# Experts: residual loaded behind the weights, factors stored in 16-byte pieces and read with a stride

**Trace summary.** One profiled execution on the slowest core, in us unless ns is written; L12 is line 12 of the kernel. 1 busy time (PEld: TensorE's weight loads), 2 busy tenths in 40 slices (PEclk: granted clock), 3 DMA queues, 4 the chain that ended last, 5 costly groups with the idle time before them and its releaser, 6 DMA issues.

```text
span 634.0 us, 9665 instructions
## 1 busy us (share of the span) xinstructions
PE 612.2 (97%) x3004; PEld 510.9 (81%) x3004; DVE 479.7 (76%) x904; ACT 384.1 (61%) x664; POOL 301.1 (48%) x359
## 2 busy tenths in 40 slices
PE   7999999999999999999999999999999999999993
PEld 7877888878888878888878878888877878887882
DVE  5879957978767978677978787978594858576756
ACT  4783617681727582636575236677866786968661
POOL 4872904874115874016762022674462546362422
PEclk9999999999999999999999999999998999999998
DMA  8103002012002021001033134456656475875302
GB/s 265 58 1 100 2 0 68 1 37 96 3 0 68 1 70 63 0 0 66 0 122 110 18 102 70 161 57 193 78 180 82 159 85 170 119 146 159 102 1 99
DMA packets 45250, 49.32 MB, mean 78 GB/s; under 512 B 6432, under 2 KB 40992, under 8 KB 45216
## 3 DMA queue, kind: packets, MB, share of 16 engines
q1 hardware_dynamic: 44512, 47.97, 30.2%
q10 hardware_dynamic: 704, 0.93, 0.6%
HBM read 40.10 MB, written 8.80 MB: 77 GB/s over the span
## 4 chain that ended last, share of the span: by engine, by line
PE 71%; DMA 8%; POOL 7%; ACT 5%; DVE 5%; issue 3%; SPq 1%; POOLq 0%; ACTq 0%; DVEq 0%
PE A L59 14%; PE A L61 14%; PE A L60 14%; PE W L59 10%; PE W L61 9%; PE W L60 9%; DMA out<-xr 4%; DMA ratio_row<-ratios 3%; POOL xr L692 1%; DMA xin<-in_x 1%; PE W L1624 1%; POOL e L673 1%; DVE h_lo L1463 1%; DVE xraw L1422 1%; ACT l L985 1%
## 5 line engine op out<-in xcount | busy, mean ns | idle before, releaser
L842 ACT ACTIVATE kn_hi<-W 128x512 fp32r<-128x512 f32 x64 | 38.2, 596 | 109.7 <-DVE W L1288 109.4
L59 PE MATMUL A<-kn_hi,v_lo 128*128 128x512 f32 x256 | 99.9, 390 | 0.0
L61 PE MATMUL A<-kn_hi,v_hi 128*128 128x512 f32 x256 | 99.7, 390 | 0.0
L60 PE MATMUL A<-kn_lo,v_hi 128*128 128x512 f32 x256 | 99.7, 390 | 0.0
L1463 DVE TENSOR_TENSOR h_lo<-h,h_hi 128x512 fp32r<-128x512 f32 x64 | 48.1, 760 | 48.0 <-ACT h L1015 48.0
L1014 ACT ACTIVATE h_hi<-A,b1c 128x512 fp32r<-128x512 f32 x64 | 44.4, 693 | 43.4 <-PE A L61 38.2
L1283 DVE SCALAR_TENSOR_TENSOR kt<-W,bias 128x512 f32<-128x512 f32 x64 | 43.9, 686 | 31.5 <-PE W L61 31.2
L697 POOL TENSOR_TENSOR w_lo<-w_raw,w_hi 128x512 fp32r<-128x512 f32 x32 | 46.3, 1451 | 39.4 <-ACT w_hi L1041 39.3
L1274 DVE TENSOR_TENSOR kn_lo<-W,kn_hi 128x512 fp32r<-128x512 f32 x64 | 43.9, 686 | 17.5 <-ACT kn_hi L842 16.4
L59 PEld LDWEIGHTS A<-kn_hi,v_lo 128*128 128x128 f32 x256 | 48.0, 188 | 10.8 <-issue 0.6
L61 PEld LDWEIGHTS A<-kn_hi,v_hi 128*128 128x128 f32 x256 | 48.1, 188 | 10.2
(11 more groups left out here) (226 smaller groups left out, 1724.1 us busy)
## 6 DMA issues: line engine op xcount, KB each, us to landing
w_raw<-in_w SPq DMA_DIRECT2D x16, 1024.0 KB, 8.1
xres<-in_x SPq DMA_DIRECT2D x8, 512.0 KB, 3.6
x_dram<-xres SPq DMA_DIRECT2D x8, 512.0 KB, 3.0
xf<-x_dram SPq DMA_DIRECT2D x16, 256.0 KB, 4.6
xr<-x_dram SPq DMA_DIRECT2D x16, 256.0 KB, 2.9
out<-xr SPq DMA_DIRECT2D x14, 256.0 KB
xin<-in_x SPq DMA_DIRECT2D x3, 1024.0 KB, 5.8
ratio_row<-ratios SPq DMA_DIRECT2D x8, 256.0 KB, 5.1
```

The source lines that it names most:

```text
L59: nc.tensor.matmul(out, w_lo, x_hi, start=start, stop=False)
L60: nc.tensor.matmul(out, w_hi, x_lo, start=False, stop=False)
L61: return nc.tensor.matmul(out, w_hi, x_hi, start=False, stop=stop)
L842: nc.scalar.activation(kn_hi[:, n % KR, :], W[n % 2][:, :], ACT.Copy).then_inc(kn_hi_ready, 1)
```

**Starting point.**

- median of 3 runs: 636.18 us (632.4, 636.18, 637.37)
- the profiled execution: 635.78 us, span 634.0 us
- TensorE matmul busy: 612.2 us, 97%
- VectorE, ScalarE, GpSimd busy: 479.7, 384.1, 301.1 us
- moved by DMA: 49.32 MB, 78 GB/s over the span
- DMA packets, of them under 512 B: 45250, 6432

**Task.**

```python
x = x + layernorm(attention(layernorm(x)))
x = x + layernorm(ffn(layernorm(x)))
# ffn(x), over N = 4096 tokens, D = 256, DFF = 1024, E = 8
x_attn = layernorm(x_flat, ln_g, ln_b) @ attn_w + attn_b + x_flat
g = x_attn.reshape(2, E, 256, D)                 # each expert gets 2 x 256 tokens by position
h = gelu(einsum('metd,edf->metf', g, w1) + b1)
y = einsum('metf,efd->metd', h, w2) + b2
out = gelu(y @ next_w + next_b)
```

**Modification.** SyncE's sequence in the experts is reordered. Before, an iteration issued x, w1, w2, the store of the factors, the store of the result, the load of the residual (which waits for that store to have landed), and the load of the factors' row. After, the iteration begins with the load of the factors' row, then come x, w1, w2, the residual of expert e-1, and the two stores. The residual is thus issued after the weights, and its wait for the result's store stands behind them. The factors lie in DRAM in the order (p t) instead of (t p): a partition's four floats make one piece of 16 bytes instead of four of 4 bytes. VectorE reads the row with a stride of four floats in exchange.

```diff
-        ratios_v = ratios.rearrange("(t p) -> p t", p=P)
+        ratios_v = ratios.rearrange("(p t) -> p t", t=TH)
...
-                with nc.allow_non_contiguous_dma(reason="512 floats, one for each token"):
-                    sp.dma_start(ratios_v, ratio[:, :, 0]).then_inc(ratio_stored, 16)
+                sp.dma_start(ratios_v, ratio[:, :, 0]).then_inc(ratio_stored, 16)
...
             load_w2(1)
             store_ratio(2)
             store_half(1)
-            load_residual(0)
             load_ratio(2)
-            sp.wait_ge(x2_stored, 32 * B)
             load_x(3)
             load_w1(2)
             load_w2(2)
+            load_residual(0)
             store_ratio(3)
             store(0)
-            load_residual(1)
-            load_ratio(3)
+            sp.wait_ge(x2_stored, 32 * B)
             with sp.Fori(2, NX - 2) as e:
+                load_ratio(e + 1)
                 load_x(e + 2)
                 load_w1(e + 1)
                 load_w2(e + 1)
+                load_residual(e - 1)
                 store_ratio(e + 2)
                 store(e - 1)
-                load_residual(e)
-                load_ratio(e + 2)
+            load_ratio(NX - 1)
             load_w1(NX - 1)
             load_w2(NX - 1)
+            load_residual(NX - 3)
             store(NX - 3)
             load_residual(NX - 2)
             store(NX - 2)
...
-                nc.vector.tensor_tensor(xa[:, k, :], turn_bank(e, k)[:, :], ratio_row[:, :], ALU.mult
+                nc.vector.tensor_tensor(xa[:, k, :].rearrange("d (t p) -> d t p", p=P),
+                                        turn_bank(e, k)[:, :].rearrange("d (t p) -> d t p", p=P),
+                                        ratio_row[:, :].rearrange("d (p t) -> d t p", t=TH), ALU.mult
                                         ).then_inc(x4T_ready, 1)
```

**Estimate beforehand.** TensorE was taken to set the pace in the experts. Ending one meeting was worth 2.4 + 1.6 = 4 us, of which 3 us were taken off the median as runs scatter: 633 us, range 629 to 637.5 us.

**Outcome.** About level: a run takes 0.36% less time than it did.

| | before | changed |
|---|---|---|
| median | 634.36 us (629.87 to 641.53, 20 runs) | 632.06 us (631.40 to 633.77, 20 runs) |
| profiled execution | 635.78 us, span 634.0 us | 633.77 us, span 632.0 us |
| DMA packets under 512 B | 6432 | 3361 |

The ratio is 0.9964, with a 95% interval of 0.9947 to 0.9981: 2.3 us less. What stands out more is the scatter. The runs of the kernel before spread over almost 12 us, those of the changed kernel over 2.4 us. The profiled execution of the changed kernel is its slowest run; the one of before lies 1.4 us above its median, so single spans are not subtracted here.

What follows compares the result with a forecast made beforehand.

Steps and rivals of the forecast that it cites:

- the order: SyncE's transfers in the experts: without residual and row ahead, weights land some 3 us sooner, ending one loss of 4 us.
- the strided read: VectorE's product with the row of factors: reading the row with a stride should cost the same 0.68 us.
- the meeting of two instructions: At 470 us, late weights make xa_lo meet GpSimd's addition: TensorE waits 2.4 us, lower clock costs 1.6 us more.
- the 9 us of the result's store: Ahead of the row and weights in each expert: taking it out from there is worth little by itself.
- TensorE set the pace: In the eight experts: TensorE sets the pace, having waited 9 us in all from 330 us to the end.
- The residual behind 2 MB of weights: In the experts: it lands about 15 us after the last weight split, against 17.6 us when needed.
- The bad case: New transfer times make GpSimd's addition meet xa_lo in three experts, 2.4 + 1.6 us each, against one now: 644 us.

**Why the time came out as predicted, and by another way.**

The prediction was 633 us in a range of 629 to 637.5 us; 632.06 us was measured. The sum came near, but two of its steps missed, both in the direction of too good a time, and a term that it put at nothing, the size of the pieces, made up for both: the order gained nothing instead of some 4 us, the strided read cost 3.1 us instead of nothing, and the pieces gained 5.5 us. That the sum came out near is luck. The forecast also started from 636.18 us, the median of three runs, and took off 3 us; over twenty runs the kernel before had 634.36 us, and 2.3 us came off.

**The main cause is the size of the pieces.** With the old order of transfers, the factors stored in 16-byte pieces and their row read plainly, the kernel took 628.76 us against 634.29 us for the kernel before beside it (ratio 0.9913, 0.9881 to 0.9944): 5.5 us less. The strided read that the pieces call for gives 3.1 us back: the full change took 631.83 us in the same comparison. That leaves 2.5 us, and 2.3 us was measured at first (634.36 to 632.06 us). The prediction had no term for the pieces. (Their size, their number and their DRAM addresses changed together and were not tried apart.) The size of their gain depends on how the kernel before happens to run: in another group, on another chip, that kernel had a median of 631.84 us, the new order with 16-byte pieces and a plain read took 628.46 us (ratio 0.9943, 0.9920 to 0.9966), and with the stride, in the old order, nothing was left of the gain (631.86 us, ratio 0.9995, 0.9972 to 1.0017).

**The step that failed first: the order was to bring the gain.** The prediction said that with no residual and no row ahead of them the weights would land some 3 us sooner, and that this would end the meeting of two instructions: GpSimd's addition of the residual and VectorE's xa_lo, the low part of the experts' input, for which TensorE waits. With the new order and 4-byte pieces the kernel took 632.61 us against 631.84 us (ratio 0.9999, 0.9968 to 1.0029), still scattered over 4 us and with a pair of xa_lo of 3.64 us, though the weights were in time there. With the pieces changed, the order made no difference either: 628.46 us with the new order and a plain read, 628.76 us with the old one; read with the stride, 631.86 us in the old order and 631.83 us in the new. Each of these four scattered over 1.2 us or less, so they can be set side by side, though the two of a pair ran at different times.

**What was read wrongly.** The prediction took the 9 us of the result's store as a given that the order could get around. They came from what was queued just ahead of it: the store of 2 KB of factors in 512 pieces of 4 bytes. With 128 pieces of 16 bytes the result's store lands in 2.3 or 2.4 us, in either order. The pieces themselves take little: in the kernel before, their packets took 4.0 us in all, spread over sixteen DMA engines, against 1.2 us with 16-byte pieces. But the 544 packets of the result's store behind them took 128 us instead of 25 us. Over the whole kernel the packets took 30.2% of the engines' time before and 23.8% after, with 47.97 MB moved in both. The Trainium skill, in "DMA: Bandwidth & Descriptors", section "Why small descriptors are slow (HBM only)", names a fixed overhead per packet and 32 bytes of metadata for each operation. By that rule small pieces cost time of their own. The trace agrees with that in direction only (4.0 us against 1.2 us); the loss lies in the packets of 1 KB behind them.

**What the small pieces cost is luck, not a constant.** While the store behind them is out, what needs a transfer can come late, and whether TensorE feels it differs from run to run: of 35 runs of the kernel before, 33 scattered over 628.83 to 636.49 us, and two took 638.3 and 638.4 us. Its fastest run came within 0.4 us of the 628.46 us of the kernel with 16-byte pieces and a plain read beside it, whose runs scattered over 1.1 us. The profiles caught several forms of one lateness: the weights late on ScalarE (1.80 us), GpSimd's addition taking its turn ahead of xa_lo (4.59 us for a pair that otherwise takes 1.47 us), and, in two other kernels with 4-byte pieces, pauses of ScalarE (3.77 and 1.50 us), of VectorE (2.46 or 2.47 us, four times) and of GpSimd (2.41 us) whose end the profile puts down to no engine and no transfer. Every one of them lies in a stretch in which the result's store was still out. One guess is that the engines' own instruction loads were held up behind the pieces. The traces do not bear it out: while these pauses lasted, they record no packet on the queues that load instructions. What the engines waited for stays open. The meeting at 471.6 us, on which the prediction built its whole gain, was real, in the one profile taken of that kernel. These are windows of 2 us of the kernel before (the busy times of TensorE, its weight loads, VectorE, ScalarE and GpSimd, then the granted clock, the DMA share and GB/s; the share sums the times of the packets that start in a window, so it can exceed 1):

```profile
474.00:476.00 2.00, 0.04 (x1) 0.00 (x0) 2.00 (x2) 0.78 (x2) 1.66 (x1) 1.00 0.77 139
...
478.00:480.00 2.00, 2.00 (x6) 1.58 (x5) 0.13 (x1) 0.64 (x2) 0.00 (x0) 0.50 1.17 8
```

TensorE stood idle from 474 us while VectorE was still at xa_lo, and then ran at half its clock, the lower of its two levels. But keeping the two instructions apart, and changing nothing else, left the kernel at 632.13 us against 631.84 us. It was one form among several. On the meeting the Trainium skill, "SBUF — State Buffer", section "SBUF: two separate sides", says that VectorE with two SBUF inputs and a GpSimd instruction that reads SBUF lock the shared port for a whole instruction and the loser waits. The trace agrees: the addition ran from 471.59 for 2.40 us, and the first xa_lo beside it took 2.92 us. The second took 1.75 us beside GpSimd's next instruction (from 473.95 for 1.71 us). In the next expert the addition starts at 505.40, just as xa_lo ends.

**The step that failed second: the strided read was to cost the same 0.68 us.** It takes 1.06 us at a stride of 16 bytes, 0.76 us more for the pair. That was not hidden: the split h_lo stands right behind it on VectorE, and TensorE waits 0.3 us for it once in each of six experts. The experts are 29.47 us apart with the strided read and 28.88 us with the plain one; 0.59 us in each of six experts make 3.5 us, close to the 3.1 and 3.4 us between the medians. The wait makes up half of the 0.59 us; the other half was not traced. Whether the view with three dimensions has a part beside the stride was not tried. The same page of the Trainium skill, section "Door 1: The DMA port swizzle (why `[64,N]` ≈ `[32,N]`)", describes SBUF lines of 16 bytes that want two accesses each for full rate. A stride of 16 bytes makes one access in each line, and the 1.06 us against 0.68 us agree with that. The same note counts a stride of 4 fp32 values as free; here that stride was not free, and the measurement decides.

**What held.** TensorE set the pace throughout; the row of factors came sooner (3.7 us from issue to landing instead of 5.1 us), and the prediction was right that this by itself is worth little: with the new order and 4-byte pieces the row took 3.7 us too, and the kernel gained nothing. The residual behind 2 MB of weights was in time: GpSimd's addition started as soon as the factors and xa_lo let it. The loss at the one meeting was sized about rightly: the experts on either side of it stood 33.16 us apart in the kernel before and 28.88 us where nothing disturbed them, 4.3 us against the 4 us of the forecast. The bad case, three meetings and 644 us, did not come.

**What to carry to other kernels.**

Look for transfers of a few bytes a piece even when they move almost nothing: here 2 KB in 512 pieces took almost no DMA time of their own, and the price showed up on other rows, as a slow store behind them, late weights, and a scatter between runs. When a kernel's runs scatter far more than its neighbour's, ask what the fastest run avoids; here the fastest of 35 (628.83 us) lay close to the time without the small pieces and the stride (628.46 us). And where a layout is mended on one side by a stride on the other, price the strided side from the engine that reads it, and look what stands right behind it.

**What was unexpected of the hardware.**

- Of a store of 512 KB in two transfers, each landed in 2.3 us behind 128 pieces of 16 bytes, and the last in about 9 us behind 512 pieces of 4 bytes on the same queue. The small pieces' own packets took 4.0 us in all; the store's 544 packets took 128 us instead of 25 us.
- VectorE's float32 product of 128x512 took 0.68 us with a plain second operand and 1.06 us with one read at a stride of 16 bytes; the first operand lay in PSUM in both.
- Engines paused for 1.50 to 3.77 us with no releaser that the profile names, in two of the three kernels that store the 4-byte pieces and in none of the five with 16-byte pieces. No packet of an instruction queue was recorded meanwhile.
